# Multiplying constants in TensorE's waits ahead of eleven groups of a transformer decoder layer

## What was changed

Eleven groups get fillers: as soon as the bank is free, TensorE multiplies constants into the group's own bank, 6 to 28 times, and then waits for the group's operands. Each filler opens and closes its own accumulation, and the group's first real product overwrites the bank. Ten groups multiply `identr` by the 384 columns of `maskr`; the first, `qkT` 0, which precedes `maskr`, multiplies `ident` by `ident` (128 columns, plain float32). In six functions the wait for the operands moves behind `begin`, for all groups of the kind, so that the fillers stand ahead of it. There are 160 fillers per core.

```diff
--- before.py
+++ after.py
@@ -227,6 +227,11 @@
 BANK_OF = dict(GROUPS)
 USES = {x: [n for n, bank in GROUPS if bank == x] for x in BANKS}
 assert len(BANK_OF) == len(GROUPS)
+
+
+
+FILLERS = {("qkT", 0): 14, ("sg", 0, 0): 20, ("sg", 1, 0): 20, ("sg", 2, 0): 6, ("sg", NT - 1, HP - 1): 6, ("pT", NT - 1, HP - 1): 8,
+           ("x2T", NT - 2): 16, ("x2T", NT - 1): 16, ("x3T", 0): 28, ("rowT", 1): 13, ("x3T", 2): 13}
 
 CONSTS_READY = 8
 
@@ -1403,13 +1408,25 @@
                 emitted.append((name, BANK_OF[name]))
                 if at(name) > 1:
                     pe.wait_ge(evac[BANK_OF[name]], at(name) - 1)
+                fill(name)
                 return bank(*name)
+
+            def fill(name):
+
+                for _ in range(FILLERS.get(name, 0)):
+                    if name == ("qkT", 0):
+                        nc.tensor.matmul(bank(*name)[:, 0:P], ident[:, :], ident[:, :], start=True, stop=True)
+                    else:
+                        nc.tensor.matmul(bank(*name)[:, 0:3 * P], identr[:, :], maskr[:, :, :].rearrange("p i n -> p (i n)"),
+                                         start=True, stop=True)
 
             def end(ins, *name):
                 ins.then_inc(full[BANK_OF[name]], 1)
 
-            def turn(name, t, src):
+            def turn(name, t, src, ready=None):
                 dst = begin(name, t)
+                if ready:
+                    pe.wait_ge(*ready)
                 for k in range(KC):
                     ins = nc.tensor.transpose(dst[:, k * P:(k + 1) * P], src[:, k * P:(k + 1) * P], ident[:, :])
                 end(ins, name, t)
@@ -1428,8 +1445,8 @@
                 end(ins, name, t)
 
             def turn_qk(t):
+                dst = begin("qkT", t)
                 wait_evac(pe, "qk", t)
-                dst = begin("qkT", t)
                 for j in range(4):
                     ins = nc.tensor.transpose(dst[:, j * P:(j + 1) * P], qk_tm[:, t % 2, j * P:(j + 1) * P], ident[:, :])
                 end(ins, "qkT", t)
@@ -1485,9 +1502,9 @@
                 end(ins, "s", c, u)
 
             def feature_scores(c, u):
+                dst = begin("sg", c, u)
                 if u % (H // 4) == 0:
                     pe.wait_ge(fs_loaded[u // (H // 4)], 96 * (c + 1))
-                dst = begin("sg", c, u)
                 for i in range(2):
                     h = 2 * u + i
                     ins = nc.tensor.matmul(dst[:, i * 256:(i + 1) * 256], qfs[:, h, :],
@@ -1495,8 +1512,8 @@
                 end(ins, "sg", c, u)
 
             def turn_probs(c, u):
+                dst = begin("pT", c, u)
                 pe.wait_ge(p_ready, c * HP + u + 1)
-                dst = begin("pT", c, u)
                 for i in range(2):
                     for k in range(slots(c)):
                         o = (i * slots(c) + k) * P
@@ -1557,8 +1574,7 @@
                 end(ins, "proj", c)
 
             def turn_x2(t):
-                pe.wait_ge(ln2_ready, t + 1)
-                turn("x2T", t, xh[:, t, :])
+                turn("x2T", t, xh[:, t, :], (ln2_ready, t + 1))
 
             def context_gates(half, k=range(KC)):
 
@@ -1576,8 +1592,8 @@
                 end(ins, "gate", half)
 
             def turn_gates(half):
+                dst = begin("rowT", half)
                 pe.wait_ge(expn_ready, half + 1)
-                dst = begin("rowT", half)
                 for i in range(HT):
                     t = half * HT + i
                     for w, r in enumerate((R_G, R_ABS)):
@@ -1616,8 +1632,7 @@
                 end(ins, "hv", half, p)
 
             def turn_x3(t):
-                pe.wait_ge(ln3_ready, t + 1)
-                turn("x3T", t, xh[:, t, :])
+                turn("x3T", t, xh[:, t, :], (ln3_ready, t + 1))
 
             def expert_logits(half):
                 dst = begin("z", half)
```

## The computation

```python
x = x + attn(layernorm(x)); x = x + mlstm(layernorm(x), ctx, ctx); x = x + experts(layernorm(x))

def attn(x):                       # q, k, v = heads of x @ Wqkv.T + b
    q_prime, q_ls = features(q); k_prime, k_ls = features(k)      # exp(x_dash - diag - max) + 1e-4
    kv = cumsum(k_prime[..., :, None] * v[..., None, :], axis=-3)
    global_out = einsum('bhlm,bhlmd->bhld', q_prime, kv)
    g_scores = q_prime @ k_prime.T * SCALE + mask                 # mask: j <= i and j >= i - 128
    global_qk = where(g_scores <= 0, 0, g_scores)
    l_scores = q @ k.T * SCALE + mask
    ...                                                           # log_norm, g_prime_scale
    local = softmax(l_scores - log_norm) - global_qk * g_prime_scale
    return (local @ v + global_out * g_prime_scale) @ out_w.T + out_b

def mlstm(q, k, v):                # gates from [q, k, v]; D from cumulated log-sigmoids and their running maximum
    C = (q @ k.T / 8) * D
    h = (C / (maximum(abs(C.sum(-1)), exp(-max_log_D)) + eps)) @ v
    return normalised(h) * outnorm_weight

def experts(x):
    w = sigmoid(x @ Wg + bg); w = w * (w > 0.5)
    return einsum('te,etd->td', w, relu(x @ W1 + b1) @ W2 + b2)
```

## Baseline

| core 6, span 419.7 us | busy us | share |
|---|---|---|
| TensorE matmul | 352.3 | 84% |
| TensorE weight load | 294.4 | 70% |
| VectorE | 238.1 | 57% |
| ScalarE | 203.9 | 49% |
| GpSimd | 91.4 | 22% |

### Profiler output for the unedited kernel

One profiled execution on the slowest core, in us unless ns is written; L12 is line 12 of the kernel. 1 busy time (PEld: TensorE's weight loads), 2 busy tenths in 40 slices (PEclk: granted clock), 3 DMA queues, 4 the chain that ended last, 5 costly groups with the idle time before them and its releaser, 6 DMA issues.

```text
span 419.7 us, 6114 instructions; the slowest of 8 cores (407.3 to 419.7 us)
## 1 busy us (share of the span) xinstructions
PE 352.3 (84%) x2203; PEld 294.4 (70%) x2203; DVE 238.1 (57%) x499; ACT 203.9 (49%) x445; POOL 91.4 (22%) x117
## 2 busy tenths in 40 slices
PE   0677847689899996672699979999999999999995
PEld 0246636367587674461599978999889888989984
DVE  3869866547547666467736634466364546455322
ACT  1432647437346353331464434676465656656442
POOL 2543453234423535344251100000000000000000
PEclk9989778959859998886589969999999999999999
DMA  6529479654543811031111000143323231500001
GB/s 168 103 63 198 133 172 132 174 84 138 125 127 102 214 52 50 0 102 50 50 52 50 2 0 2 52 150 102 100 102 100 79 123 41 160 2 0 2 2 50
DMA packets 48430, 35.75 MB, mean 85 GB/s; under 512 B 7560, under 2 KB 45968, under 8 KB 48400
## 3 DMA queue, kind: packets, MB, share of 16 engines
q1 hardware_dynamic: 48128, 34.57, 32.1%
q10 hardware_dynamic: 272, 0.79, 0.6%
HBM read 28.53 MB, written 6.82 MB: 84 GB/s over the span
## 4 chain that ended last, share of the span: by engine, by line
PE 65%; DVE 13%; DMA 9%; SPq 4%; ACT 3%; issue 3%; POOL 1%; POOLq 0%; ACTq 0%; DVEq 0%
PE bankA L1704 9%; PE bankB L1724 7%; PE bankC L1724 6%; PE bankC L1704 6%; PE bankB L1704 5%; DMA f_dram<-split 4%; PE bankE L1724 4%; PE bankD L1724 4%; DMA split<-f_dram 3%; PE bankD L1514 2%; PE bankC L1503 2%; PE bankB L1493 2%; DMA bo_bc<-in_bo 2%; PE bankD L1614 2%; PE bankA L1599 1%
## 5 line engine op out<-in xcount | busy, mean ns | idle before, releaser
L1387 DVE TENSOR_TENSOR hidr<-kf,hidr 128x512 fp32r<-128x512 f32 x64 | 44.3, 692 | 91.3 <-ACT kf L953 91.0
L720 POOL TENSOR_TENSOR E<-E,GP 128x512 f32<-128x512 f32 (+1 forms) x32 | 37.1, 1161 | 69.3 <-DVE GP L1107 69.1
L1704 PE MATMUL bankA<-qkhl,split 128*128 128x512 f32 (+1 forms) x192 | 44.0, 367 | 0.0
L951 ACT ACTIVATE hidr<-bankA,b1p 128x512 fp32r<-128x512 f32 (+1 forms) x32 | 20.3, 635 | 38.2 <-PE bankA L1704 38.2
L923 ACT ACTIVATE GP<-bankC 128x512 f32<-128x512 f32 (+1 forms) x32 | 17.4, 544 | 39.2 <-PE bankC L1503 39.0
L1724 PE MATMUL bankC<-split,hidr 128*128 128x256 f32 x240 | 34.8, 288 | 0.0
L1704 PEld LDWEIGHTS bankA<-qkhl,split 128*128 128x128 f32 x192 | 31.3, 189 | 4.9 <-issue 0.3
L1724 PE MATMUL bankB<-split,hidr 128*128 128x256 f32 x240 | 33.8, 282 | 0.7 <-DVE hidr L1387 0.7
L1724 PEld LDWEIGHTS bankB<-split,hidr 128*128 128x128 f32 x240 | 32.0, 189 | 3.4 <-DVE hidr L1387 1.4
L1724 PEld LDWEIGHTS bankC<-split,hidr 128*128 128x128 f32 x240 | 32.1, 197 | 0.1
L1704 PE MATMUL bankB<-qkhl,split 128*128 128x256 f32 (+1 forms) x144 | 29.8, 352 | 1.1 <-DVE qkhl L1237 1.1
(11 more groups left out here) (293 smaller groups left out, 737.4 us busy)
## 6 DMA issues: line engine op xcount, KB each, us to landing
wraw<-in_w SPq DMA_DIRECT2D x16, 512.0 KB, 3.6
split<-f_dram SPq DMA_DIRECT2D x48, 96.0 KB
f_dram<-split SPq DMA_DIRECT2D x8, 512.0 KB, 4.9
qk_tm<-in_w SPq DMA_DIRECT2D x8, 512.0 KB, 3.8
wqkv_sb<-in_w SPq DMA_DIRECT2D x8, 512.0 KB, 4.7
split<-qk_dram SPq DMA_DIRECT2D x48, 64.0 KB, 3.3
qk_dram<-qkhl SPq DMA_DIRECT2D x4, 512.0 KB, 4.5
wqkv_sb<-in_wqkv ACTq DMA_DIRECT2D x1, 768.0 KB, 6.3
```

Source lines behind the costliest of these rows:

```text
L720: nc.gpsimd.tensor_tensor(e, e, GW[:, u % 2, :, 0:slots(c), :], ALU.add).then_inc(p_ready, 1)
L951: nc.scalar.activation(hidr[:, n % RING, 0, i * w:(i + 1) * w], bank("up", n)[:, i * w:(i + 1) * w], ACT.Relu, bias=b1p[:, e, k:k + 1])
L1387: nc.vector.tensor_tensor(hidr[:, n % RING, 1, :], hid[:, n % RING, :], hidr[:, n % RING, 0, :].bitcast(F32), ALU.subtract).then_inc(hid_s ...
L1704: ins = nc.tensor.matmul(dst[:, o:o + chunks * P], w1p[e % 2][w][:, c, k * P:(k + 1) * P], x3[s][:, c, tokens], start=m == 0, stop=m == le ...
```

## Timing with the edit

Faster: a run takes 3.0% less time than it did.

With the fillers the kernel takes 408.43 us (median of 4 runs, 407.05 to 411.08) against 420.79 us before (4 runs in the same comparison): a ratio of 0.9703, 95% interval 0.9644 to 0.9762. Twelve microseconds, 3.0%.

What follows compares the result with a forecast made beforehand. Up to about 250 us TensorE alternates with waits, then works nearly alone; the change acts on the granted clock behind waits. Gains less 1.5 us for late fillers sum to about 14.5 us: 407 us predicted, between 398 and 416.

Steps and rivals of the forecast that it cites:

- The opening of chunk 1: Start of attention chunk 1: 10.0 us of TensorE work at clock 0.50, of which 4 us was to come back.
- The opening of chunk 2: Start of attention chunk 2: 13.5 us at clock 0.52, 4.5 us to come back; next load may end a wait.
- Behind the gates' transposes of the second half: The stretch from 207 us, with 7.0 us at clock 0.64, was to give back 2.5 us.
- Behind the third expert transpose: An up product takes 2.91 instead of 1.54 us, down product and transposes lose as much: 3 us to come back.
- The other groups: Remaining groups with fillers, which end in waits for VectorE or ScalarE: 2 us to come back.
- Fillers that run into the data: Fillers still running when the operands arrive: 1.5 us taken off the gain.
- the forecast's opening step: Profiled core, 12.4 us behind core 5, clock 0.902 against 0.928: 0.026 of span, 11 us, about enough to order them.

Runs made afterwards that it cites:

- run 13: Not a label: the text reads "in that run" and "13 fillers"; that run is the change without its fillers inside the last chunk, 410.95 us, ratio 0.9755.

## Looking back

### Why the prediction was right

The forecast was 407 us (398 to 416), from a sum of low-clock stretches behind waits. The kernel took 408.43 us. Main cause: the fillers keep TensorE's clock at its full level of 2.4 GHz through waits after which it fell to 1.2 GHz. Time at half clock fell from 73.1 to 25.2 us on the mean of the cores, and the same twelve expert products took 1.63 instead of 2.91 us. With the fillers removed, and the waits left where the change puts them, the kernel took 422.18 us, as before (ratio 1.003).

The Trainium skill, page "TensorE: Matmul & The Clock Gate", section "What's actually happening", puts it as a throttled default that activity releases. These traces agree: with fillers at three groups only, 13 that began at half clock took 3.25 us on core 0, and the 6.7 us of real products behind them had a granted clock of 1.00.

Term by term, with the slowest core of each profile and, where it differs, the mean of the cores:

- **The opening of chunk 1, forecast at 4 us: too large.** From its first feature scores to those of chunk 2 the mean fell from 26.9 to 24.9 us. Part of the low clock stayed (0.62 on core 2): 2.1 us of that core's wait were still idle. With 31 instead of 20 fillers there the idle time and the low clock of chunk 1 were gone on all eight cores, but even so the chunk took 23.6 us at the least, so some 3.3 us was all that there was.
- **The opening of chunk 2, forecast at 4.5 us: somewhat small for the core that the profile shows, too large for the mean.** On the slowest cores it went from 14.3 to 8.7 us. Four of the eight cores had never lost the clock there, and on the mean the chunk, from its first feature scores to those of chunk 3, fell from 26.8 to 24.4 us.
- **Behind the gates' transposes of the second half, forecast at 2.5 us: as forecast.** From these transposes to the third expert transpose, 37.2 to 34.7 us on the mean, and every core within 0.4 us of that.
- **Behind the third expert transpose, forecast at 3 us: a matter of luck.** The slowest core gained 2.7 us. On the mean it is 1.2 us, and in an execution with all fillers taken out no core lost the clock there.
- **The other groups, forecast at 2 us: about right.** Between the chunk-3 output transpose and the fourth transpose of the second layer norm 1.3 us came back. Between that and the gates' transposes nothing did, see below.
- **Fillers that run into the data, forecast at 1.5 us of loss: seen as a loss of time in one place, and smaller on the mean.** In the last chunk the slowest core took 2.5 us more than the slowest core before, counted from its first feature scores to the third transpose of the second layer norm. On the mean the last chunk lost 0.4 us, and with its two sets of fillers taken out it took 30.0 instead of 30.1 us, so the loss is within what the cores differ by. Elsewhere the loss can come and go: in that run 13 fillers at half clock took 4.0 instead of 2.4 us on four cores and ran about 1 us into the data.

On the mean of the cores these terms come to about 9 us, not to the 14.5 us of the forecast, and the mean span fell by 9.3 us. The median time, which the slowest core sets, fell by 12.4 us. So the mechanism was right, but the sum was read from one slow core and was too large, and some luck is in how near 408.43 is to 407.

**Where the rest of the clock went.** 47.9 us less at half clock are at most 24 us of work, and the mean span got 9.3 us shorter. So the forecast's opening step, which took a difference of 0.026 in mean clock for 11 us of span, is too generous: before the change cores 0 and 1 already differed by 0.013 in clock and by only 0.4 us in span. At least part of the difference lies in stretches that TensorE does not set. From the fourth transpose of the second layer norm to the gates' transposes, core 6 before and core 2 after (length; PE, PEld, DVE, ACT, POOL busy; PEclk, DMA):

```profile
189.97:206.15 16.18, 5.82 (x22) 3.88 (x23) 13.73 (x32) 3.98 (x9) 6.98 (x6) 0.55 0.20 65
```

```profile
185.10:201.06 15.96, 11.28 (x64) 9.43 (x64) 13.76 (x32) 3.98 (x9) 7.05 (x6) 1.00 0.21 67
```

The clock goes from 0.55 to 1.00, TensorE's busy time doubles by fillers, and the stretch is as long as it was: VectorE works 13.7 us of it. Chunk 0 did not get shorter either. With 31 instead of 20 fillers ahead of the loads of chunks 0 and 1 its clock was 1.00 throughout on five cores, and it took 23.7 us on the mean against 23.3 without any: the wait for the next chunk's operands, which come through DRAM, was gone, but 5.5 us of fillers stood in its place. That version took 411.79 us in all.

What stays open: whether the last chunk is better with its two sets of fillers or without (0.9703 and 0.9755 of the time before, with overlapping intervals); why the clock falls behind some waits and not behind others of the same length; and how the cores' spread in an execution, 397.4 to 409.3 us, divides into clock and loads.

### What to carry to other kernels

Read the granted clock of the stretch behind each long wait of TensorE, and price only what TensorE itself sets there: the product that takes twice as long and that something waits for. Constants multiplied into the bank that is about to be overwritten buy that time back if they stand in the wait and leave little of it idle; a wait for the bank itself cannot be filled through that bank. Make them end before the data come: past that point each one is on the path, and a full clock gives nothing where a load or another engine ends the stage.

### What was not expected of the hardware

The same wait costs the clock on some cores and not on others. Ahead of the third expert transpose all eight cores idled 2.6 us before the change, and the first 11 to 13 us behind it were, on core 1 and on core 6:

```profile
244.50:256.00 11.50, 11.50 (x94) 10.71 (x95) 5.33 (x13) 5.85 (x16) 0.00 (x0) 1.00 0.00 1
```

```profile
243.45:256.00 12.55, 12.55 (x84) 12.16 (x84) 4.27 (x9) 5.48 (x15) 0.00 (x0) 0.76 0.00 1
```

The Trainium skill, page "TensorE: Matmul & The Clock Gate", section "What's actually happening", calls the window in which activity is watched free-running, not reset when the kernel starts; waits of equal length that end differently agree with that, though no run here shifts one wait alone. So a term read from one core of one trace may be a matter of where its wait fell, and the mean of the cores is the better price.

A short wait can be a dear one: 1.56 us ahead of chunk 2 on core 6, after a stretch at the full clock, was followed by 14.3 us at 0.52, although TensorE was busy in 13.5 us of them. Four of the eight cores lost the clock there before. With six fillers of 1.2 us in all ahead of it none did, not even in the run with fillers at three groups only.
